# Residual sums in TensorE's accumulation, and the scaled norm kept in PSUM

### What is the reference?

```python
# shift_tokens: the upper 64 of the 128 features come from the token before
xs = shift_tokens(x)
q, k, v = split(xs @ Wqkv)                   # 128 -> 3 * 1024, 16 heads of 64
q, k = rotary(l2norm(q) * qs), rotary(l2norm(k) * ksc)
sim = bq @ bk.T * 8                          # windows of 32, each with the one before it
x = x + (softmax(sim) @ bv) @ Wo             # residual 1
xs = shift_tokens(x)
xn = (xs - mu) / sqrt(var + 1e-5) * g + bln
a, gate = split(xn @ W1 + b1)
x = x + (a * gelu(gate)) @ W2 + b2           # residual 2
```

### What was edited?

The residual is added by TensorE: ahead of the weights' matmuls, two matmuls with a 64x64 block of the identity put `x_in` (or `x_mid`) into `mm_y`, and the others accumulate on it. ScalarE then writes the sum to `x_mid` (a copy) or to `x_in` (with the bias b2), each in two halves; VectorE's two additions are gone, except in the two units of the middle attention. The normalised and scaled input of the feed-forward part is written back over `pv_spread` in PSUM instead of to `xh` in SBUF, and the offset is added from there. The order of the calls is new on all engines; the loops have one step less, since the calls are also counted from another point of the loop. In this excerpt of the diff, the middle of VectorE's new list and the reordering lists of TensorE and ScalarE are given as they are after the change.

```diff
-STEPS = range(UNITS + 3)
+STEPS = range(UNITS + 2)
...
+            def add_to_y(x, t):
+
+                for r, xr in zip((slice(0, 64), slice(64, 128)), halves(x, t)):
+                    pe.matmul(mm_y[r], ident[r, r], xr, start=True, stop=False, skip_group_check=True)
...
# out_proj(m, b), TensorE
                         pe.wait_ge(in_set, 2 * (m + 2))
                     else:
                         pe.wait_ge(stack_done, 2 * (2 * TILES - 1))
+                    if is_ffn(m):
+                        add_to_y(x_in, m % TILES)
                 for c in range(4 * b, 4 * b + 4):
-                    last = pe.matmul(mm_y, w_o(layer)[:, c, :], oT[:, c, :], start=(c == 0), stop=(c == HP - 1),
-                                     skip_group_check=True)
+                    last = pe.matmul(mm_y, w_o(layer)[:, c, :], oT[:, c, :], start=(c == 0 and not is_ffn(m)),
+                                     stop=(c == HP - 1), skip_group_check=True)
...
# ffn_out(m), TensorE
                 pe.wait_ge(gelu_done, NCH * (f + 1))
+                add_to_y(x_mid, m % TILES)
                 for c, (_, k) in enumerate(HCH):
                     pe.wait_ge(hid_done, NCH * f + c + 1)
-                    last = pe.matmul(mm_y, w_2(f)[0:k, c, :], hid[0:k, c, :], start=(c == 0), stop=(c == NCH - 1),
+                    last = pe.matmul(mm_y, w_2(f)[0:k, c, :], hid[0:k, c, :], start=False, stop=(c == NCH - 1),
                                      skip_group_check=True)
...
+            @for_units(FFN_UNITS)
+            def set_mid(m):
+                f = ffn_unit(m)
+                act.wait_ge(wo_done, m + 1)
+
+                if f:
+                    act.wait_ge(cen_filled, CENTRED_AT[("ffn", FFN_UNITS[f - 1])] + 1)
+                for dst, y in zip(halves(x_mid, m % TILES), both(mm_y)):
+                    act.activation(dst, y, ACT.Copy).then_inc(mid_set, 1)
+
+            @for_units(FFN_UNITS)
+            def set_next(m):
+                t, l, f = m % TILES, ffn_layer(m), ffn_unit(m)
+                done = stack_done if m in LAST_OF_F1 or m in LAST_OF_F2 else in_set
+                act.wait_ge(y_done, f + 1)
+                if t == 0:
+
+                    act.wait_ge(pj_filled, PJ * (m + 2))
+                for dst, y, b in zip(halves(x_in, t), both(mm_y), both(b2)):
+                    act.activation(dst, y, ACT.Identity, bias=b[:, l:l + 1]).then_inc(done, 1)
...
-            @for_units(ALL_UNITS)
+            @for_units(B_UNITS)
             def add_attention(m):
-                for dst, x, y in zip(halves(x_mid, t), halves(x_in, t), both(mm_y)):
-                    dve.tensor_tensor(dst, x, y, ALU.add).then_inc(mid_set, 1)
...
# ffn_scale, ffn_offset, VectorE
-                dve.scalar_tensor_tensor(out=xh[:, :], in0=cen[:, :], scalar=ln_g[:, l:l + 1], in1=pv_spread,
+                dve.scalar_tensor_tensor(out=pv_spread, in0=cen[:, :], scalar=ln_g[:, l:l + 1], in1=pv_spread,
                                          op0=ALU.mult, op1=ALU.mult).then_inc(xh_done, 1)
-                dve.tensor_scalar(xn[:, :], xh[:, :], ln_b[:, l:l + 1], None, ALU.add).then_inc(xn_done, 1)
+                dve.tensor_scalar(xn[:, :], pv_spread, ln_b[:, l:l + 1], None, ALU.add).then_inc(xn_done, 1)
...
-            def add_ffn(m):
-                for dst, y, x, b in zip(halves(x_in, t), both(mm_y), halves(x_mid, t), both(b2)):
-                    dve.scalar_tensor_tensor(out=dst, in0=y, scalar=b[:, l:l + 1], in1=x, op0=ALU.add,
-                                             op1=ALU.add).then_inc(done, 1)
```

More of the change, by code:

```diff
@@ L215, in build @@
         rstd = sb("rstd", [128, 1])
-        xh = sb("xh", [128, 128])
         xn = sb("xn", [128, 128])
@@ L602, in _ @@
             for step in STEPS:
-                between_stacks(step - 2, 1)
-                between_stacks(step - 2, 2)
                 between_stacks(step - 2, 3)
@@ L609, in _ @@
                 project_qk(step, 2)
-                between_stacks(step - 2, 5)
                 values(step - 1, 0)
                 project_qk(step, 3)
+                between_stacks(step - 2, 5)
                 values(step - 1, 1)
@@ L615, in _ @@
                 out_proj(step - 1, 1)
+                transpose_qk(step, 0)
+                transpose_qk(step, 1)
+                mid_centre(step - 1)
                 project_v(step, 0)
-                mid_centre(step - 1)
-                transpose_qk(step, 0)
                 mid_var(step - 1)
-                transpose_qk(step, 1)
                 scores_mask(step, 0)
                 transpose_qk(step, 2)
-                scores_mask(step, 1)
+                project_v(step, 1)
                 mid_spread(step - 1)
@@ L628, in _ @@
                 ffn_hidden(step - 1, 0)
+                scores_mask(step, 1)
                 scores(step, 1)
                 ffn_out(step - 1)
-                project_v(step, 1)
                 between_stacks(step - 1, 0)
+                between_stacks(step - 1, 1)
+                between_stacks(step - 1, 2)
         @block.scalar
@@ L758, in _ @@
             for step in STEPS:
-                exps(step - 1, 1)
                 take_v(step - 1, 1)
                 between_stacks(step - 2, 1)
+                exps(step - 1, 1)
                 take_squares(step, 0)
+                take_squares(step, 1)
                 place_before(step - 1, 0)
-                take_squares(step, 1)
+                take_qk(step, 0)
+                take_squares(step, 2)
+                take_qk(step, 1)
                 place_before(step - 1, 1)
-                take_squares(step, 2)
-                take_qk(step, 0)
-                take_qk(step, 1)
                 take_qk(step, 2)
+                take_squares(step, 3)
                 outputs(step - 1, 0)
-                take_squares(step, 3)
+                between_stacks(step - 2, 2)
                 outputs(step - 1, 1)
+                set_mid(step - 1)
                 mid_squares(step - 1)
+                take_qk(step, 3)
                 drain_qk(step, 0)
@@ L776, in _ @@
                 drain_qk(step, 2)
-                take_qk(step, 3)
-                between_stacks(step - 2, 2)
                 take_v(step, 0)
                 gelu(step - 1, 0)
+                gelu(step - 1, 1)
                 drain_qk(step, 3)
-                gelu(step - 1, 1)
                 gelu(step - 1, 2)
                 exps(step, 0)
+                set_next(step - 1)
                 between_stacks(step - 1, 0)
@@ L991, in transpose_weights @@
                               pr[:, b * 512:(b + 1) * 512]).then_inc(prT_set, 1)
-            @for_units(ALL_UNITS)
+            @for_units(B_UNITS)
             def add_attention(m):
-                t = m % TILES
                 dve.wait_ge(wo_done, m + 1)
-                if not is_ffn(m):
-                    dve.tensor_tensor(tile(xT, t), tile(xT, t), mm_y, ALU.add).then_inc(x_b, 1)
-                    return
-                for dst, x, y in zip(halves(x_mid, t), halves(x_in, t), both(mm_y)):
-                    dve.tensor_tensor(dst, x, y, ALU.add).then_inc(mid_set, 1)
+                dve.tensor_tensor(tile(xT, m % TILES), tile(xT, m % TILES), mm_y, ALU.add).then_inc(x_b, 1)
             @for_units(FFN_UNITS)
@@ L1025, in ffn_gated @@
                                          op1=ALU.mult).then_inc(hid_done, 1)
-            @for_units(FFN_UNITS)
-            def add_ffn(m):
[L1029 to L1034, removed]
-                for dst, y, x, b in zip(halves(x_in, t), both(mm_y), halves(x_mid, t), both(b2)):
-                    dve.scalar_tensor_tensor(out=dst, in0=y, scalar=b[:, l:l + 1], in1=x, op0=ALU.add,
-                                             op1=ALU.add).then_inc(done, 1)
             def add_stack(m):
@@ L1112, in _ @@
             for step in STEPS:
[L1113 to L1135, removed]
                 weight_sums(step - 1, 1)
-                between_stacks(step - 2, 3)
                 invert_sums(step - 1, 1)
-                between_stacks(step - 2, 4)
+                between_stacks(step - 2, 5)
                 transpose_weights(step - 1, 0)
                 turn(step, 0)
-                between_stacks(step - 2, 5)
+                sum_squares(step, 0)
                 transpose_weights(step - 1, 1)
-                sum_squares(step, 0)
+                sum_squares(step, 1)
+                between_stacks(step - 2, 6)
                 turn(step, 1)
-                between_stacks(step - 2, 6)
-                sum_squares(step, 1)
                 qk_root(step, 0)
@@ L1151, in _ @@
                 turn(step, 2)
-                add_attention(step - 1)
-                qk_root(step, 1)
-                mid_root(step - 1, 0)
+                qk_root(step, 1)
+                turn(step, 3)
+                mid_root(step - 1, 0)
+                mid_root(step - 1, 1)
+                mid_root(step - 1, 2)
+                mid_root(step - 1, 3)
+                mid_root(step - 1, 4)
```

(32 more changed lines are left out.)

### Where does the old version spend its time?

How to read it: one execution, slowest core, us unless ns; L and a number is a source line. 1 busy time by engine, 2 the same in 40 slices (tenths; PEclk the granted TensorE clock), 3 DMA queues, 4 the chain that set the end, 5 groups by cost and what they waited for, 6 DMA issues and landing times.

```text
span 683.0 us, 13902 instructions; the slowest of 8 cores (678.8 to 683.0 us)
## 1 busy us (share of the span) xinstructions
PE 525.1 (77%) x4828; PEld 349.8 (51%) x4828; DVE 525.4 (77%) x1419; ACT 406.8 (60%) x756; POOL 369.1 (54%) x471
## 2 busy tenths in 40 slices
PE   4667787878787877876967878877878787878755
PEld 3434564546455644643735445645645464546445
DVE  2368888888988898885253778988888889888962
ACT  1034866676676668665544556668666766766662
POOL 6156558546755765483030754765585567556640
PEclk9989999999999999997979899999999999999987
DMA  8501022021111120110201111120220211100000
GB/s 246 175 0 62 3 69 88 1 95 62 61 35 63 63 93 3 62 63 0 96 0 62 45 51 63 64 94 2 74 84 1 96 62 62 33 1 2 0 5 5
DMA packets 6117, 36.74 MB, mean 54 GB/s; under 512 B 672, under 2 KB 928, under 8 KB 2592
## 3 DMA queue, kind: packets, MB, share of 16 engines
q1 hardware_dynamic: 6048, 35.86, 15.2%
HBM read 35.73 MB, written 0.13 MB: 53 GB/s over the span
## 4 chain that ended last, share of the span: by engine, by line
DVE 40%; PE 24%; POOL 17%; issue 13%; ACT 4%; DMA 2%; POOLq 0%; DVEq 0%; SPq 0%; ACTq 0%
POOL dense L1189 5%; DVE turned L945 5%; PE sc L458 5%; POOL rot L1202 4%; POOL pr L1176 4%; POOL rot L1211 4%; PE mm L523 3%; PE pj L406 3%; DVE mx L954 3%; DVE xn L1016 3%; DVE sc L961 2%; PE pv L523 2%; PE tp L432 2%; DVE ssq L900 2%; PE pv L365 2%
## 5 line engine op out<-in xcount | busy, mean ns | idle before, releaser
L1176 POOL TENSOR_TENSOR pr<-pr,rs 128x512 f32<-128x512 f32 x52 | 53.3, 1042 | 201.5 <-DVE rs L982 201.5
L406 PE MATMUL pj<-attn_w,x_in 128*128 128x512 f32 x192 | 106.3, 657 | 57.4 <-DVE turned L945 32.3
L1202 POOL TENSOR_TENSOR rot<-turned 128x512 f32<-128x512 f32 x96 | 121.0, 1270 | 32.8 <-DVE turned L945 30.8
L945 DVE TENSOR_TENSOR turned<-pj,tabs 128x1024 f32<-128x1024 f32 x96 | 116.9, 1218 | 7.1 <-ACT sq L666 4.9
L1211 POOL TENSOR_TENSOR rot<-rot,rn 128x512 f32<-128x512 f32 x96 | 99.1, 1042 | 39.8 <-PE tp L432 31.5
L1189 POOL COPY dense<-prT 32x256 f32<-32x256 f32 x208 | 81.7, 393 | 16.3 <-issue 4.0
L406 PEld LDWEIGHTS pj<-attn_w,x_in 128*128 128x128 f32 x192 | 32.1, 197 | 114.0 <-DVE turned L945 58.0
L666 ACT ACTIVATE sq<-pj 128x512 f32<-128x512 f32 x96 | 57.4, 598 | 54.8 <-PE pj L406 53.6
L432 PE MATMUL tp<-early_sb,rot 128*128 128x128 f32 x416 | 65.6, 282 | 17.7 <-POOL rot L1211 16.5
L689 ACT ACTIVATE kT<-tp 64x512 f32<-64x512 f32 x104 | 61.6, 592 | 16.8 <-PE tp L432 15.6
L709 ACT ACTIVATE dense<-prT 32x256 f32<-32x256 f32 x156 | 64.6, 414 | 8.5 <-DVE prT L990 6.7
(11 more groups left out here) (155 smaller groups left out, 961.7 us busy)
## 6 DMA issues: line engine op xcount, KB each, us to landing
attn_w<-attn_w SPq DMA_DIRECT2D x26, 1024.0 KB, 5.8
ffn_w<-ffn_w SPq DMA_DIRECT2D x12, 533.0 KB, 3.9
late_sb<-late SPq DMA_DIRECT2D x1, 1547.5 KB, 10.3
early_sb<-early SPq DMA_DIRECT2D x1, 321.0 KB, 4.0
out<-out_sb SPq DMA_DIRECT2D x2, 64.0 KB, 1.6
```

The source lines that it names most:

```text
L406: pe.matmul(pj[j % 2][:, :], x, w_qk(layer)[:, j * 512:(j + 1) * 512], start=True, stop=True).then_inc(pj_filled, 1)
L945: dve.tensor_tensor(turned[:, j, :, :].rearrange("p k (h c) -> p k h c", c=DH), by_head(pj[j % 2][:, :]).unsqueeze(1).to_broadcast([128, 2 ...
L1176: pool.tensor_tensor(p, p, rs[:, b * HALF:(b + 1) * HALF].unsqueeze(2).to_broadcast([128, HALF, CTX]), ALU.mult).then_inc(p_normed[b], 1)
L1202: pool.tensor_tensor(dst, by_cos, by_sin[:, :, ::-1, :], ALU.add).then_inc(added, 1)
```

### How fast was the old version?

| | |
|---|---|
| time before, median of 3 runs | 684.94 us (684.84 to 685.62) |
| the profiled execution | 684.74 us, its span 683.0 us on the slowest core |
| cores | 678.8 to 683.0 us |
| TensorE matmul busy | 525.1 us (77%) |
| TensorE weight load busy | 349.8 us (51%) |
| VectorE busy | 525.4 us (77%) |
| ScalarE busy | 406.8 us (60%) |
| GpSimd busy | 369.1 us (54%) |
| chain that ended last, by engine | VectorE 40%, TensorE 24%, GpSimd 17%, issue 13%, ScalarE 4%, DMA 2% |

### Faster or slower?

The edit saved 2.7% of the run time.

| | before | after |
|---|---|---|
| time, median | 685.15 us (684.84 to 685.62, 4 runs) | 667.36 us (663.92 to 667.53, 4 runs) |
| ratio, 95% interval | | 0.9728 (0.9696 to 0.9760) |
| profiled execution, its span | 684.74 us, 683.0 us | 667.29 us, 665.4 us |
| spans of the cores | 678.8 to 683.0 us | 657.9 to 665.4 us |
| mean granted TensorE clock of the cores | 0.961 to 0.972 | 0.942 to 0.959 |

What follows compares the result with a forecast made beforehand. VectorE was taken to bound the 24 feed-forward units; 0.6 + 0.3 + 0.3 = 1.2 us a unit, times 24 about 29 us, gave 656 us, in 8 cases of 10 between 641 and 673 us.

Steps and rivals of the forecast that it cites:

- VectorE bounds the loop, and its unbroken stretch shortens: 24 feed-forward units: VectorE has 20.34 us of work per 23.3 us period; x_mid adds precede the query roots, 0.6 us counted.
- VectorE's 2.93 us of idle time are mostly short gaps: In one feed-forward unit's period, the 2.93 us VectorE does not work are mostly short gaps between its instructions.
- The offset: Addition into xn: falls from 0.80 to 0.35 us reading PSUM; about 0.3 us counts, as first scores end later.
- The sum of 1.2 us a unit: Gain per feed-forward unit: 0.6 us from x_mid adds, 0.3 us from xn, 0.3 us from x_in adds.
- the count for the additions: VectorE's removed adds: x_mid's 0.6 us in full, 0.3 of x_in's 0.7 us, as second weight sums will wait for ScalarE.
- the 0.25 us put down for them: ScalarE's two x_in drains ahead of the second exponential: an estimated 0.25 us each.
- The identity matmuls fall largely into TensorE's waits: TensorE's eight small identity matmuls in a unit fall largely into times when it waits; no term in the sum.
- The new order is nearly the old one from another starting point: Order of calls in the loop: otherwise only turned to another starting point, nearly the same; no term in the sum.

### Why was the prediction right in direction and range, and 11 us too fast?

The main cause of the measured 17.8 us is that VectorE, which set the loop's pace, has less to do in each of the 24 feed-forward units. (A period is the time of one unit; 20 of the 24 are steady, and the others lie at the start, in the middle and at the end. Periods are read on the slowest core.) With the whole new arithmetic but the old order of calls the kernel took 666.49 us (684.37 us for the kernel before, timed beside it), the same as the change; its period fell from 23.35 to 22.47 us. Within that, keeping the scaled norm in PSUM alone gave 676.03 us (683.87 us for the kernel before, timed beside it), 0.40 us a period, and the residual sums on TensorE and ScalarE the remaining 0.48 us. (These two shares are read in the old order, one behind the other.)

- **VectorE bounds the loop, and its unbroken stretch shortens.** Right that less work on VectorE shortens the period: in the old order by 0.88 us for 1.51 us less work (20.42 to 18.91 us), and with both additions put back on VectorE in the new order, the full-clock period was 23.45 us instead of 22.35 us.
- **VectorE's 2.93 us of idle time are mostly short gaps.** Wrong. The waits of two periods before add up to 3.7 us, 1.85 us a period: 0.85 us for the hidden projection, 0.4 us for the spread of the norm, 0.35 us for GpSimd and 0.25 us for the scores. So VectorE already waited for TensorE before the change, and the change added a wait of 0.85 us for the second exponential.
- **The offset (the addition that makes the feed-forward input `xn`) is slow because it meets GpSimd's multiply, and takes 0.35 us from PSUM (0.3 us counted).** Right for the old order, where it took 0.351 us, and counted too low: 0.40 us a period. The Trainium skill, "SBUF — State Buffer", section "Who interferes with whom", says that a VectorE instruction with at most one SBUF input, outside the 2-port modes, does not contend with GpSimd, and names `tensor_scalar` among those that can enter such a mode. The trace agrees: 0.80 us inside the multiply from SBUF, 0.35 us inside it from PSUM. In which mode the instruction ran, no run shows. But the saving is not the change's own in the new order: with the offset from SBUF put back there, the kernel took 667.58 us against 667.36 us, because the multiply had ended and the offset took 0.29 us.
- **The sum of 1.2 us a unit.** Mis-sized: 1.00 us at full clock. The first failed step is the count for the additions, 0.6 us for the x_mid additions in full and 0.3 us for those of x_in. In the old order both together brought 0.48 us; no run separates the two. ScalarE's two writes of x_in took 0.36 us each instead of the 0.25 us put down for them. Of 1.65 us less work, some 0.75 us came back as waits: the second weight sums wait 0.85 us for the exponential behind ScalarE's x_in and v, as foreseen, and the maxima 0.8 us for the scores instead of 0.25 us, which was not; the waits for the hidden projection and for GpSimd fell by 0.7 us.
- **The identity matmuls fall largely into TensorE's waits.** Half wrong. Without them the full-clock period was 21.92 instead of 22.35 us, so 0.43 us stand in the path, about half of the time of their two groups (0.44 us each). TensorE had become the engine with the largest share of the chain, 55% instead of 24%.
- **The new order is nearly the old one from another starting point.** Wrong, and the largest miss: it brought 7 of 20 steady periods at a granted clock of 0.93, which cost 8.1 us on the slowest core. Four kernels show that the order brings it: with the old order, all 20 periods are at 1.00, with the additions on VectorE and with them moved; with the new order, 9 and 7 of 20 are below. The identity matmuls don't bring it, since without them 9 of 20 are below. Windows of 2 and 3 us of TensorE in the kernel after (us, busy us and count, granted clock, DMA) show the clock itself:

```profile
126.00:128.00 2.00, 1.93 (x20) 0.68 0.03 8
128.00:130.00 2.00, 2.00 (x20) 0.50 0.00 0
130.00:132.00 2.00, 2.00 (x34) 0.97 0.01 4
151.00:154.00 3.00, 3.00 (x12) 0.50 0.00 0
```

The clock drops from 2.4 to 1.2 GHz (1.00 to 0.50) for a few microseconds while TensorE is busy, and what it did just before shows in its timeline: two pauses, of 0.89 and 1.79 us, with 1.96 us of work between them.

```profile
121.49 1.96 PE L410 MATMUL pj<-attn_w,x_in 128*128 128x512 f32 x4 [0.89 <-issue]
125.24 1.12 PE L410 MATMUL pj<-attn_w,x_in 128*128 128x512 f32 x2 [1.79 <-DVE turned L975]
126.43 1.74 PE L492 MATMUL pv<-dense,v 128*64 128x128 f32 x16
```

In the kernel before, the same two waits are 1.08 and 1.36 us; the lines are from one of its periods:

```profile
448.51 1.95 PE L406 MATMUL pj<-attn_w,x_in 128*128 128x512 f32 x4 [1.08 <-issue]
451.82 1.12 PE L406 MATMUL pj<-attn_w,x_in 128*128 128x512 f32 x2 [1.36 <-DVE turned L945]
```

In the old order with the new arithmetic the second is 1.07 us. Every kernel here with reduced periods has a longer pause in each period, of 1.79 to 1.96 us. But the pauses of 0.89 and 1.79 us stand in all 20 steady periods of the kernel after, at full clock too, so they alone don't tell in which of them the clock falls. Nor does the amount of TensorE's work: 18.79 us in a period of 23.35 us before, none reduced; 18.93 us in 22.35 us after, seven reduced; 19.59 us in 22.47 us with the old order and the new arithmetic, none.

With matmuls put into the second pause the clock stayed at 1.00 in all 20 steady periods of the profiled core, and the kernel took 659.51 us, 7.9 us less than the change. So the clock's cost is gone when TensorE does more there; whether the same matmuls elsewhere would do as well was not tried. The Trainium skill, "TensorE: Matmul & The Clock Gate", section "HAM oscillation — how this bites in real kernels", tells of a loop whose matmuls wait 3 to 5 us for DMA in every turn and start every turn at the lower clock. This case agrees in kind, but its waits are shorter (1.79 us, with a clock of 0.50 from some 1.5 us behind it), and the clock falls only in some turns: 7 of 20 on the slowest core, 2 of 20 on the core that took 657.9 us.

- **The order's own gains were not forecast either:** about 4.7 us between the stacks (112.4 to 107.7 us) against 0.9 us with the old order and the new arithmetic. The difference, 3.8 us, offsets about half of what the clock took.

Put together: 24 units at 1.2 us were 28.8 us. Measured were 20 periods at 1.00 us and 5.7 us in the middle and at the two ends, together 25.7 us, and 8.1 us of it went to the clock, which leaves 17.6 us. Of the 11 us missing, 3 are the sizes and 8 the clock.

What stays open: which call of the new order lengthens the pause from 1.36 to 1.79 us, and why only some periods fall to the lower clock. Moving the second value projection back alone left the pause at 1.79 to 1.88 us and 8 of 20 periods reduced, and took 680.85 us. Nor did a run of the new order try the second exponential ahead of the v copy, where it stands in the old one.

### What carries over to other kernels?

When work leaves the engine that sets a loop's pace, take the engine that comes next and ask how much of its own chain gets longer: here 1.65 us less work bought 1.00 us. A reordering that keeps the busy times can still change where TensorE pauses; compare the granted clock period by period before and after: the mean over the span (0.964 and 0.942 on the slowest cores) doesn't show that 7 of 20 periods fell to 0.93 and none did before. And two remedies for one delay, moving a colliding instruction in time and taking its operand from PSUM, don't add up.

### What did the runs show of the hardware?

- More TensorE work made the kernel faster: 1.33 us of matmuls a period whose results are overwritten, in a pause of 1.79 us kept the clock at 1.00 and took the time from 667.36 to 659.51 us, and drew the cores together (654.9 to 657.1 us instead of 657.9 to 665.4 us).
- Reduced-clock periods come on different cores at different turns, with the same program: spans of 657.9 us (2 such periods) to 665.4 us (7). The kernel's time is that of its slowest core: 663.92 us where that core had a mean granted clock of 0.949, and 667.29 to 667.53 us where it had 0.941 or 0.942. The kernel before spread less (684.84 to 685.62 us).
- The same one-input VectorE addition took 0.80 us from SBUF inside a GpSimd multiply, 0.29 us from SBUF beside none, and 0.35 us from PSUM either way.
